# Writing out the loops of a four-layer cross-attention kernel and re-ordering its transfers, transposes, weight splits and residual additions

**Profiler page.** One profiled execution on the slowest core, in us unless ns is written; L12 is line 12 of the kernel. 1 busy time (PEld: TensorE's weight loads), 2 busy tenths in 40 slices (PEclk: granted clock), 3 DMA queues, 4 the chain that ended last, 5 costly groups with the idle time before them and its releaser, 6 DMA issues.

```text
span 1660.1 us, 25256 instructions
## 1 busy us (share of the span) xinstructions
PE 1592.0 (96%) x8160; PEld 1327.9 (80%) x8160; DVE 1090.2 (66%) x1825; ACT 770.2 (46%) x1353; POOL 882.5 (53%) x809
## 2 busy tenths in 40 slices
PE   7999999999999999999999999999999999999998
PEld 6998887778778877878777877887788877787786
DVE  6677558765776567655876577656865587657764
ACT  4566566434633364335642463336433564246331
POOL 4040456555745574556655574557455665557430
PEclk9999999999999999999999999999999999999999
DMA  8899462122311221122212231122212221222101
GB/s 328 288 328 376 177 233 65 53 64 77 121 45 46 103 99 60 51 91 80 88 54 65 77 121 44 46 103 100 60 51 91 79 88 56 65 77 96 44 8 51
DMA packets 118452, 172.18 MB, mean 104 GB/s; under 512 B 35761, under 2 KB 69041, under 8 KB 112177
## 3 DMA queue, kind: packets, MB, share of 16 engines
q1 hardware_dynamic: 115424, 153.16, 28.1%
q10 hardware_dynamic: 2736, 16.78, 2.5%
q0 software_dynamic: 160, 0.53, 0.1%
HBM read 118.53 MB, written 51.91 MB: 103 GB/s over the span
## 4 chain that ended last, share of the span: by engine, by line
PE 47%; issue 25%; POOL 17%; DVE 5%; ACT 4%; DMA 2%; SPq 1%; POOLq 0%; DVEq 0%; ACTq 0%
PE OB L382 10%; PE OB L384 10%; PE OB L383 10%; POOL foldN L1251 4%; PE SB L382 3%; PE SB L384 3%; PE SB L383 3%; PE TB L496 2%; POOL xqhl L1236 2%; POOL xhl L1257 2%; POOL foldM L1251 2%; POOL wqo L1154 2%; POOL wraw L1147 1%; POOL prob L1228 1%; PE MX L382 1%
## 5 line engine op out<-in xcount | busy, mean ns | idle before, releaser
L1228 POOL TENSOR_TENSOR prob<-prob,small 128x512 f32<-128x512 f32 x256 | 281.3, 1101 | 392.6 <-DVE small L1031 392.6
L783 ACT ACTIVATE pT<-TB 128x512 fp32r<-128x512 f32 x192 | 114.0, 594 | 279.9 <-PE TB L496 279.9
L1012 DVE SCALAR_TENSOR_TENSOR prob<-SB,aux 128x512 f32<-128x512 f32 x128 | 88.2, 689 | 198.4 <-PE SB L384 198.4
L1222 POOL TENSOR_TENSOR prob<-prob,small 128x512 f32<-128x512 f32 x128 | 133.8, 1046 | 151.4 <-DVE small L1006 151.4
L382 PE MATMUL SB<-foldM,xhl 128*128 128x512 f32 x512 | 202.0, 395 | 9.1 <-POOL foldM L1251 6.9
L382 PE MATMUL OB<-pT,foldN 128*128 128x512 f32 x512 | 205.9, 402 | 3.7 <-DVE pT L913 3.7
L913 DVE TENSOR_TENSOR pT<-TB,pT 128x512 fp32r<-128x512 f32 x192 | 127.9, 666 | 115.4 <-ACT pT L783 114.8
L383 PE MATMUL OB<-pT,foldN 128*128 128x512 f32 x512 | 200.3, 391 | 0.0
L384 PE MATMUL OB<-pT,foldN 128*128 128x512 f32 x512 | 200.3, 391 | 0.0
L384 PE MATMUL SB<-foldM,xhl 128*128 128x512 f32 x512 | 199.7, 390 | 0.0
L383 PE MATMUL SB<-foldM,xhl 128*128 128x512 f32 x512 | 199.4, 389 | 0.0
(11 more groups left out here) (159 smaller groups left out, 4117.2 us busy)
## 6 DMA issues: line engine op xcount, KB each, us to landing
prob<-in_wkvM_dram SPq DMA_DIRECT2D x32, 512.0 KB, 6.6
ring<-s_fm SPq DMA_DIRECT2D x64, 256.0 KB, 3.2
ring<-s_fn SPq DMA_DIRECT2D x64, 256.0 KB, 2.6
out_dram<-x ACTq DMA_DIRECT2D x15, 1024.0 KB, 4.0
wraw<-in_wqG_dram SPq DMA_DIRECT2D x8, 1024.0 KB, 5.0
s_fm<-prob SPq DMA_DIRECT2D x32, 256.0 KB, 5.3
s_fn<-x SPq DMA_DIRECT2D x32, 256.0 KB, 5.0
ring<-in_xT_dram SPq DMA_DIRECT2D x32, 256.0 KB, 3.2
```

The costliest lines, as they stand in the source:

```text
L783: act.activation(pT[:, t % 2, 0, :], t_bank(ph, t)[:, :], ACT.Copy).then_inc(S["pt_hi"], 1)
L1012: dve.scalar_tensor_tensor(out=own, in0=bank, scalar=M_SCALE, in1=row, op0=ALU.mult, op1=ALU.add).then_inc(S["biased"], 1)
L1222: pool.tensor_tensor(own, own, hmax[u % 2].unsqueeze(2).broadcast_to([P, HH, KEYS]), ALU.subtract).then_inc(S["evac"], 1)
L1228: pool.tensor_tensor(own, own, rsum[u % 2].unsqueeze(2).broadcast_to([P, HH, KEYS]), ALU.mult).then_inc(S["normed"], 1)
```

**Starting point.**

| what | value |
|---|---|
| time, median of three | 1660.46 us |
| profiled execution: time, span | 1661.89 us, 1660.1 us |
| TensorE (PE) busy | 1592.0 us, 96%, 8160 instructions |
| VectorE (DVE) busy | 1090.2 us, 66% |
| ScalarE (ACT) busy | 770.2 us, 46% |
| GpSimd (POOL) busy | 882.5 us, 53% |
| granted TensorE clock, mean | 0.997 |

**Task.**

```
# layers 0 and 2
xn = rmsnorm(x, norm_w)
q = xn @ wq;  k = cond @ wk;  v = cond @ wv
scores = einsum('btgrd,bsgd->bgrts', q, k) / sqrt(32)
out = x + einsum('bgrts,bsgd->btgrd', softmax(scores), v) @ wo
# layers 1 and 3
q = x @ Wq;  k = ctx @ Wk;  v = ctx @ Wv
logits = einsum('bhqd,bhkd->bhqk', q, k) / 8 + col_bias     # -20 at chosen keys where the mask is 0
out = einsum('bhqk,bhkd->bhqd', softmax(logits), v) @ Wo + bo + x
```

**Change tried.**

- All hardware loops are written out in the program, with constants in the waits.
- Prologue: the third and fourth loads of folding weights, the load of the first wq, the stores of the first grouped keys and values and the reload of `wG` are issued later in the DMA queue; the first four x chunks are loaded and their first two split earlier.
- The second query projection of each iteration (`q_bound` with `ph` 1) has transposes 0, 1, 2 and products 0, 1 of phase 1 between its chunks; `grouped_grouped` goes on from transpose 3 and product 2.
- wo is split into `wqo` chunk by chunk, each behind the query chunk that used the slot, and no longer between the score steps of phase 1.
- From the second iteration on, the first four parts of `foldM` are loaded ahead of block 1's x chunks and split in phase 0 instead of phase 1.
- Residual additions (`xnew` of phases 0 and 1) stand ahead of the last softmax sums on VectorE; the last iteration's first two `pt_lo` stand ahead of its last scores. On GpSimd some normalizations stand behind splits.

The diff, cut to its core:

```diff
@@ sync, prologue
             for n in range(4):
                 w_load(n)
-                f_load(n)
+                if n < 2:
+                    f_load(n)
...
-            sp.dma_start(wraw[:, :, :], wqG[0]).then_inc(S["ld_w"], 16)
-            for i in range(GROUP):
-                g_store(0, i)
-            for n in range(2):
-                sp.dma_start(wG[:, n], wkvG[1, n]).then_inc(wg_in[n], 16)
             for n in range(4, MASKED + 9):
                 if n < MASKED:
                     w_load(n)
+                if n == 5:
+                    for i in range(GROUP):
+                        g_store(0, i)
+                    for i in range(2):
+                        sp.dma_start(wG[:, i], wkvG[1, i]).then_inc(wg_in[i], 16)
+                    f_load(2)
+                    f_load(3)
...
+                if n == 11:
+                    sp.dma_start(wraw[:, :, :], wqG[0]).then_inc(S["ld_w"], 16)
...
-                if n == 24:
+                if n == 20:
                     sp.wait_ge(f_st[0], 4 * 64)
-                    for c in range(DC):
-                        sp.dma_start(ring[:, c, :], xT[0, 0, :, c, :]).then_inc(ld_ring[c], 16)
+                if 20 <= n < 20 + DC:
+                    sp.dma_start(ring[:, n - 20, :], xT[0, 0, :, n - 20, :]).then_inc(ld_ring[n - 20], 16)
@@ sync, body
                     for c in range(DC):
-                        ring_load(4 + c, x_of(1)[:, c, :])
+                        half_load(0, c, ("x_lo", 8 * it + c + 1), ("x_sq", 8 * it + c + 1))
                     sp.wait_ge(S["stored0"], 16 * it)
                     sp.dma_start(X[0][:, :, :], x_of(0)).then_inc(S["ld_x0"], 16)
-                for c in range(DC):
-                    half_load(8 + c, 0, c)
+                    for c in range(DC):
+                        ring_load(c, x_of(1)[:, c, :], ("fa_lo", 4 * it + c + 1))
...
-            body(0, 0, True, False)
-            with sp.Fori(1, BATCH) as it:
-                body(it, 0, False, False)
-            with sp.Fori(BATCH, ITS - 1) as it:
-                body(it, 1, False, False)
-            body(ITS - 1, 1, False, True)
+            for it in range(ITS):
+                body(it, it // BATCH, it == 0, it == ITS - 1)
@@ tensor, q_bound
                 for c in range(DC):
-                    if c == DC - 1 and not (first and ph == 0):
-                        transposes(it, ph, 0, first)
-                        if ph == 0:
-                            transposes(it, ph, 1, first)
+                    if ph == 1 and c > 0:
+                        transposes(it, 1, c - 1, first)
+                        if c > 1:
+                            product(it, 1, c - 2, first)
+                    elif c == DC - 1 and not first:
+                        transposes(it, 0, 0, first)
+                        transposes(it, 0, 1, first)
@@ tensor, grouped_grouped
-                for u in range(STEPS):
-                    if u > 0:
-                        transposes(it, 1, u, first)
-                        product(it, 1, u - 1, first)
-                    if u >= 3:
-                        out_part(it, 1, (u - 3) // 2, (u - 3) % 2)
-                    scores(it, 1, u, first)
-                product(it, 1, KC - 1, first)
-                out_part(it, 1, 2, 1)
+                scores(it, 1, 0, first)
+                for u in range(1, STEPS):
+                    if u + 2 < KC:
+                        transposes(it, 1, u + 2, first)
+                    if u + 1 < KC:
+                        product(it, 1, u + 1, first)
+                    if u == STEPS - 2:
+                        scores(it, 1, u, first)
+                    if u + 1 < KC:
+                        out_part(it, 1, (u - 1) // 2, (u - 1) % 2)
+                    if u != STEPS - 2:
+                        scores(it, 1, u, first)
@@ scalar, prologue and ws_hi
-                elif c == 0:
-                    act.wait_ge(S["ld_w"], 32 * (it + 1))
+                else:
+                    if c == 0:
+                        act.wait_ge(S["ld_w"], 32 * (it + 1))
+                    if c < DC - 1:
+                        act.wait_ge(S["qchunk"], 4 * (2 * it + 1) + c + 1)
...
+                if n == 20:
+                    for i in range(PAIRS):
+                        act.wait_ge(g_st[i], (BATCH + 2) * 16)
+                    act.wait_ge(S["bias_b"], PAIRS)
+                    x_hi(0, 0, 0, True)
+                    x_hi(0, 0, 1, True)
@@ scalar, body, phase 1
                 x_hi(it, 1, 2, first)
+                pt_hi(it, 1, 0)
+                ws_hi(it, DC)
                 x_hi(it, 1, 3, first)
-                pt_hi(it, 1, 0)
+                pt_hi(it, 1, 1)
+                ws_hi(it, DC + 1)
+                pt_hi(it, 1, 2)
+                ot_hi(2 * it, 0)
+                ws_hi(it, DC + 2)
...
@@ vector, body
+                    if not first and u == STEPS - 1:
+                        xnew(it, 0)
                     evac(it, 0, u, first)
                     if u > 0:
                         sums(it, 0, u - 1, first)
+                    if not first and u < 4:
+                        part_lo(it, u)
...
+                if it == ITS - 1:
+                    pt_lo(ITS, 0, 0)
+                    pt_lo(ITS, 0, 1)
                 evac(it, 3, STEPS - 1, first)
                 sums(it, 3, STEPS - 2, first)
                 sums(it, 3, STEPS - 1, first)
@@ gpsimd, body
                 if not first:
+                    norm(it - 1, 3, STEPS - 3)
                     norm(it - 1, 3, STEPS - 2)
                     norm(it - 1, 3, STEPS - 1)
...
+                x_lo(it, 1, 2, first)
                 norm(it, 0, STEPS - 1)
-
-                x_lo(it, 1, 2, first)
                 x_lo(it, 1, 3, first)
+                for i in range(DC - 1):
+                    ws_lo(it, DC + i)
                 inverse(it, 1)
...
-                for u in range(STEPS):
-                    part_lo(it, 4 + u)
+                for u in range(STEPS - 2):
+                    if u < 2:
+                        part_lo(it, 4 + 2 * u)
+                        part_lo(it, 5 + 2 * u)
```

More of the change, by code:

```diff
@@ L270, in _ @@
                     kg_load(0)
+                if n == 21:
                     vg_load(0)
-                if n == 24:
+                if n == 20:
                     sp.wait_ge(f_st[0], 4 * 64)
-                    for c in range(DC):
-                        sp.dma_start(ring[:, c, :], xT[0, 0, :, c, :]).then_inc(ld_ring[c], 16)
+                if 20 <= n < 20 + DC:
+                    sp.dma_start(ring[:, n - 20, :], xT[0, 0, :, n - 20, :]).then_inc(ld_ring[n - 20], 16)
                 if n == MASKED:
@@ L287, in body @@
             def body(it, lp, first, last):
[L289 to L308, removed]
+                b = it - BATCH * lp
@@ L310, in x_of @@
+                nxt = (it + 1) // BATCH
                 def x_of(blk):
                     return xs[it, blk] if lp else xT[it, blk]
[L313 to L333, removed]
+                def ring_load(slot, src, *waits):
+                    for name, count in waits:
+                        sp.wait_ge(S[name], count)
+                    sp.dma_start(ring[:, slot, :], src).then_inc(ld_ring[slot], 16)
@@ L335, in body, with half, half_load @@
+                def half(hf, c):
+                    return sFM[lp, 4 * hf:4 * hf + 4, c, :, b, :].rearrange("t p n -> p t n")
+                def half_load(hf, c, *waits):
+                    for name, count in waits:
+                        sp.wait_ge(S[name], count)
+                    sp.dma_start(ring[:, c, :].rearrange("p (t n) -> p t n", t=4), half(hf, c)).then_inc(ld_ring[c], 16)
                 if not first:
-                    sp.wait_ge(S["scores"], value(32, -16))
+                    sp.wait_ge(S["scores"], 32 * it - 16)
@@ L337, in body @@
                     kg_load(it)
                     for c in range(DC):
-                        ring_load(c, x_of(0)[:, c, :])
+                        ring_load(c, x_of(0)[:, c, :], ("fb_lo", 12 * it + c - 3))
                     vg_load(it)
-                    sp.wait_ge(S["ws_lo"], value(8, 4))
+                    sp.wait_ge(S["ws_lo"], 8 * it + 4)
                     sp.dma_start(wraw[:, :, :], woG[lp]).then_inc(S["ld_w"], 16)
                     for c in range(DC):
-                        ring_load(4 + c, x_of(1)[:, c, :])
@@ L345, in body @@
-                    sp.wait_ge(S["stored0"], value(16))
+                        half_load(0, c, ("x_lo", 8 * it + c + 1), ("x_sq", 8 * it + c + 1))
+                    sp.wait_ge(S["stored0"], 16 * it)
                     sp.dma_start(X[0][:, :, :], x_of(0)).then_inc(S["ld_x0"], 16)
-                for c in range(DC):
-                    half_load(8 + c, 0, c)
+                    for c in range(DC):
+                        ring_load(c, x_of(1)[:, c, :], ("fa_lo", 4 * it + c + 1))
+                else:
+                    for c in range(DC):
```

(166 more changed lines are left out.)

**Predicted.** TensorE, busy 1592.0 of 1660.1 us, was taken to bound the kernel; gains of 9 + 9 + 5 + 4 + 7 + 3 = 37 us gave 1623 us, range 1606 to 1640 us.

**After the run.** Faster: a run takes 2.3% less time than it did.

The changed kernel took 1624.08 us (median of four, 1622.62 to 1624.99) against 1661.18 us, a ratio of 0.9767 with a 95% interval of 0.9756 to 0.9779: 37 us faster. Its profiled execution took 1622.62 us, with a span of 1620.8 us against 1660.1 us.

What follows compares the result with a forecast made beforehand.

Steps and rivals of the forecast that it cites:

- transposes' waits: Transposes wait 18.1 us for VectorE's split of the bank they overwrite; with foldM and wo splits leaving phase 1, 9 us gained.
- what waits hide: Ends of matmul rows are modelled, so each TensorE wait hides a little more than it shows: 4 us gained.
- waits for x: First query chunks in middle iterations wait 13.3 us for GpSimd's low part of x; most in phase 1 goes: 9 us.
- wait for foldM: The 6.9 us wait should go almost whole, GpSimd making those parts two at a time before the normalizations: 5 us.
- prologue and first iteration: Prologue's 3.7 and 2.8 us waits and a slow-clock stretch go, plus about 1 of the first 7.1 us: 7 us.
- tail: The tail's 3.73 us wait is VectorE's sums standing ahead of the first split; reversing them gives 3 us.
- Constants in the waits: Constants in place of register values may shorten the handoffs a little more; no size given.
- The way to a slower kernel: Moved foldM and wo splits delay ScalarE's pT splits; TensorE waits 6 us more in seven iterations: 1665 us; slower 0.05.

**Why the prediction was right, and where its sum was wrong.**

The prediction was 1623 us, in a range of 1606 to 1640 us; the changed kernel took 1624.08 us. That TensorE sets the time and that the moves shorten its waits was right. The shares were not: the total came out by luck, since errors of opposite sign cancelled. The steps of the sum, against the stretches of TensorE in both profiles:

| step of the prediction | counted, us | measured, us |
|---|---|---|
| transposes' waits (9) and what waits hide (4): second query projection with phase 1 | 13 | 30.6 |
| waits for x: phase 3 with the next first query projection | 9 | -6.7 |
| wait for foldM: phase 2 | 5 | 0.2 |
| prologue and first iteration | 7 | 8.8 |
| tail | 3 | 4.4 |
| phase 0, not counted | 0 | 1.7 |
| sum | 37 | 39.0 |

**The main cause of the 37 us** is the second query projection with phase 1, which fell from 42.66 to 38.28 us in each of seven iterations: 30.6 us of the 39 us between the two profiled spans. Three moves have a part in it. With the look-ahead (three transposes and two products between the query chunks) taken out again and the moved splits kept, the stretch took 40.2 us; with only the splits of foldM put back, 39.8 us; with only the splits of wo put back, 43.5 us, so that the kernel took 1659.5 us and nearly all was lost. The look-ahead needs wo about two score steps sooner than the old place of its splits delivers it: TensorE then waited 2.66 us for GpSimd at the first output product. What the other re-orderings on VectorE and GpSimd add to this stretch was not run by itself.

**The transposes' waits: right in mechanism, far too small in size.** The prediction took 9 of 18.1 us of waits for VectorE's split of the bank, and 4 us for what all waits hide. Of the 4.38 us that one such stretch lost, the wait rows show 2.4 us: 2.0 us at four transposes and 0.4 us at query chunks, with no row left after. The rows of the third iteration before, from 591 to 633.7 us:

```profile
PE TB L496 <- DVE pT L913: 2.0, 4, 0.7
PE OB L382 <- POOL xqhl L1236: 0.2, 1, 0.2
PE OB L382 <- DVE x L1044: 0.2, 1, 0.2
```

The other 2.0 us, 14 us in seven iterations, stand in no wait row. One wait of the kernel before shows how; its timeline:

```profile
609.07 0.28 PE L384 MATMUL SB<-kG,foldM 128*128 128x256 f32 x1
610.08 0.66 PE L496 MATMUL TB<-ident,prob 128*128 128x128 f32 x4 [0.73 <-DVE pT L913]
```

The row says 0.73 us idle; the starts are 1.01 us apart, where the next matmul would follow after 0.12 us, so 0.89 us was lost. Shorter delays leave no wait row at all. So the waits at these transposes were worth 14 us, not 9, and the hidden part 14 us, not 4: these are the terms that were mis-sized.

**The waits for x: the step that failed.** The prediction counted 9 of 13.3 us as gained, most of it in the second query projection, since splits now stand ahead of normalizations. But of the 13.3 us only 1.7 us, seven waits of 0.24 us, stood in the second projection; 11.6 us stood in the first, where the change left the low part of the third chunk of x behind the same two normalizations on GpSimd. Measured: 13.3 us before, 13.4 us after. Six of the waits in the first projection, of about 1.7 us each at its first product, were no waits for GpSimd, although the profile names it: TensorE spent them in the turn of its hardware loop, and with only the loops written out they vanished there. But nothing was gained, because the third chunk of x then came too late by as much; the path from the last scores through VectorE, ScalarE and two normalizations on GpSimd to that chunk sets the time of this stretch, 62.2 us before and 62.2 us at best after. In four of seven iterations the wait, now in the middle of the projection, was followed by a fall of the granted clock, and the stretch took 63.8 us. So a gain of 9 us was a loss of 6.7 us. With that one low part put ahead of the two normalizations the kernel took 1610.9 us, 13 us less, which shows the path.

**The wait for foldM: moved, not removed.** Counted 5 us; the wait of 6.9 us went, but phase 2 took 44.35 us before and 44.31 us after. A wait of a transpose for pT of 1.1 us and one of 0.4 us in the same stretch took its place, as in the third iteration after, from 615.3 to 659.6 us:

```profile
PE TB L481 <- DVE pT L916: 1.1, 1, 1.1
PE SB L364 <- issue: 0.4, 1, 0.4
```

**Prologue and tail: right, a little more than counted.** 7 us were counted for the prologue, and 7.2 us are gone before the first query product, with 1.7 us more in the projection behind it, where the clock no longer falls. The first wait of 7.1 us, of which 1 us was counted, did not shrink (7.5 us). Of the tail, 3 us were counted and 4.4 us measured: 2.7 us of the wait, and the slow products behind it. Both are read from the two traces; no run undid them singly.

**Constants in the waits:** "a little more" was expected, and the loops written out alone gave a ratio of 0.9994 (0.9984 to 1.0003).

**The way to a slower kernel** did not come true as described: the splits of foldM in phase 0 cost nothing there (30.7 us before, 30.5 us after). Another way to the same result was near: the look-ahead with both splits left in their old place took 1681.5 us, 1.1% slower than the kernel before.

**What to carry to other kernels.**

When TensorE is busy 96% of the span, measure its stretches by the starts of instructions, not by its wait rows: in the stretch that gained most the rows showed 2.4 of 4.4 us. Ahead of removing a wait, follow the next datum of the same stretch: if it arrives no sooner, the wait only moves, and one in the middle of a dense run can cost the clock as well. An order that asks for a product earlier pays only together with the order, on the other engines, that makes its operand earlier.

**What the runs showed of the hardware that was not expected.**

- The turn of a hardware loop took TensorE 1.7 us from the start of the last matmul to the first register instruction of the loop's head, while the operand of the next product had been ready for 1.4 us; from the branch it was 5.4 us. With the loop written out the next product started 0.44 us behind the last. The Trainium skill, "Trainium Architecture — The Big Picture", section "Inside one NeuronCore", says that each engine has its own instruction stream and meets the others only through semaphores; the trace agrees: through those 1.7 us GpSimd and VectorE had instructions running (a low part on GpSimd from 725.58 to 726.85 us), and the third chunk that GpSimd made next was there in time.
- The granted clock fell to its lower level (1.2 of 2.4 GHz) for some products after a wait of only 1.9 us, with TensorE dense before and after, in four of seven like places; after 0.3 and 0.6 us at the same place it fell in none. Each fall cost 1.6 us. The length of the wait alone does not tell: with only the loops written out the clock fell behind none of seven waits of 1.6 us at this place, nor behind one of 3.2 us at the first query product and one of 3.6 us in the tail, while with the low part of the third chunk put ahead of the two normalizations it fell behind one wait of 1.24 us in phase 2 of the first iteration.
- Products of 512 columns started 0.43 us apart at the lower level and 0.227 us apart at the upper one. The Trainium skill, "TensorE: Matmul & The Clock Gate", section "Wait — 56ns, not 53.3ns?", gives 426.7 and 215.7 ns for 512 columns; the trace agrees at the lower level, and for these float32r products it measured 5% more at the upper one.
